# Graph layer on one core: the type-sorted order of the nodes found with one-hot products instead of a scatter to DRAM, and bias rows spread by loads

**Profile.** One profiled execution on the slowest core, in us unless ns is written; L12 is line 12 of the kernel. 1 busy time (PEld: TensorE's weight loads), 2 busy tenths in 40 slices (PEclk: granted clock), 3 DMA queues, 4 the chain that ended last, 5 costly groups with the idle time before them and its releaser, 6 DMA issues. The chain is left out here.

```text
span 1174.3 us, 18437 instructions
## 1 busy us (share of the span) xinstructions
PE 951.5 (81%) x5419; PEld 673.6 (57%) x5419; DVE 783.2 (67%) x1624; ACT 592.6 (50%) x1546; POOL 663.8 (57%) x814
## 2 busy tenths in 40 slices
PE   7877899999984877887877787788757746999996
PEld 4665577777652444444444444444437735888885
DVE  3743466665634888888888888888839838665244
ACT  2543687878633666666666666666621112222220
POOL 2742455655557777777777777777706548552000
PEclk9989999999995888888888888888858877999998
DMA  9541232323337777777777777777617342110003
GB/s 289 104 70 37 83 123 97 117 104 116 106 140 222 231 237 239 232 228 236 238 237 231 236 234 236 239 237 237 211 59 243 106 118 74 55 32 1 1 1 110
DMA packets 94383, 180.41 MB, mean 154 GB/s; under 512 B 15915, under 2 KB 63026, under 8 KB 94282
## 3 DMA queue, kind: packets, MB, share of 16 engines
q0 software_dynamic: 39728, 129.90, 35.8%
q1 hardware_dynamic: 51233, 46.01, 12.9%
q10 hardware_dynamic: 3320, 3.30, 1.6%
HBM read 145.06 MB, written 34.09 MB: 153 GB/s over the span
## 5 line engine op out<-in xcount | busy, mean ns | idle before, releaser
L1313 POOL DMA_INDIRECT big<-kv_scratch,src_i x392 | 370.8, 946 | 125.6 <-issue 118.1
L1470 PE MATMUL ps<-big,edge 128*64 128x256 f32 x784 | 136.5, 479 | 32.2 <-DVE big L1613 17.7
L1554 DVE TENSOR_TENSOR big<-big,ps 128x1024 f32<-128x1024 f32 x98 | 119.2, 1216 | 63.8 <-DMA big<-kv_scratch,src_i 63.8
L1456 PE MATMUL ps<-edge 64*128 64x256 f32 x784 | 150.2, 515 | 4.5 <-DMA edge<-q_scratch 4.5
L1561 DVE TENSOR_REDUCE ps<-big 128x32 f32<-128x1024 f32 x98 | 119.4, 1218 | 0.1
L1456 PEld LDWEIGHTS ps<-edge 64*128 64x128 f32 x784 | 88.7, 244 | 49.8 <-issue 36.3
L1613 DVE TENSOR_TENSOR big<-big,ps 128x1024 f32<-128x1024 f32 x98 | 114.7, 1210 | 0.0
L1470 PEld LDWEIGHTS ps<-big,edge 128*64 128x64 f32 x784 | 61.8, 165 | 84.3 <-issue 39.2
L1377 ACT ACTIVATE edge<-edge 128x64 f32<-128x64 f32 x392 | 102.9, 334 | 0.0
L2000 PE MATMUL ps<-big 128*128 128x256 f32 (+1 forms) x416 | 92.7, 378 | 2.2 <-ACT big L1918 2.2
L2009 PE MATMUL ps<-big 128*128 128x256 f32 x400 | 89.1, 380 | 0.0
(11 more groups left out here) (342 smaller groups left out, 1933.0 us busy)
## 6 DMA issues: line engine op xcount, KB each, us to landing
edge<-q_scratch SPq DMA_DIRECT2D x196, 64.0 KB
big<-kv_scratch,src_i POOLq DMA_INDIRECT x392
big<-in_x SPq DMA_DIRECT2D x8, 640.0 KB, 7.4
agg_scratch<-big SPq DMA_DIRECT2D x16, 252.0 KB
xn_scratch<-big ACTq DMA_DIRECT2D x5, 640.0 KB
mix_scratch<-big SPq DMA_DIRECT2D x25, 128.0 KB, 1.7
edge<-mix_scratch SPq DMA_DIRECT2D x1, 3200.0 KB, 12.0
big<-xn_scratch SPq DMA_DIRECT2D x25, 128.0 KB, 2.0
```

The costliest lines, as they stand in the source:

```text
L1313: pool.indirect_dma_start(kv[:, s, k, :], None, kv_d[0:N, :], bass.IndirectOffsetOnAxis(ap=src_i[:, e:e + 1], axis=0)).then_inc(got[s], 16)
L1456: ins = pe.matmul(qr_ps[g % 2][:, (2 * hg + k) * D:(2 * hg + k + 1) * D], ohT[64 * hg:64 * hg + 64, g % 2, k * P:(k + 1) * P], qwin[64 * h ...
L1470: ins = pe.matmul(sum_ps[64 * hg:64 * hg + 64, :], oneh[:, s, k, hg * 64:hg * 64 + 64], kv[:, s, 2 * hg + k, D:2 * D], start=(k == 0), sto ...
L1554: dve.tensor_tensor(k_rows, k_rows, qr_ps[g % 2].rearrange("p (k d) -> p k d", d=D), ALU.mult).then_inc(pr, 1)
```

**Timings so far.**

- median of 3 runs: 1176.2 us (1175.22 to 1176.23)
- the profiled execution: 1176.04 us, span 1174.3 us
- mean granted TensorE clock: 0.883 of full speed
- busy: PE, DVE, ACT, POOL: 951.5, 783.2, 592.6, 663.8 us
- moved by DMA: 180.41 MB

**Reference program.**

```python
xn = layernorm(x)
# edge part: projection by the type of the node (6 types), attention by the type of the edge (3 types)
K = (xn @ Wk[type] + bk[type]);  Q = (xn @ Wq[type] + bq[type]);  V = (xn @ Wv[type] + bv[type])
w = softmax over all edges of one edge type of (K[src] Wa[t]) . Q[dst] * relation_pri[t] / sqrt(32)
gnn = layernorm(segment_sum(w * (V[src] Wm[t]), dst) + xn) * ln_g + ln_b
# mix part: linear attention over the nodes, then a two-layer net
k = elu(xn Wk'^T) + 1;  q = elu(xn Wq'^T) + 1;  kv = k^T v;  t = q kv / (q . sum(k))
mix = layernorm(net(layernorm(t + xn)) + layernorm(t + xn))
x = x + gnn + mix
x = x + ffn(layernorm(x)) on the selected half of the nodes, + layernorm(x)
```

**Patch.** The slot of each node (`pos_f`) is split into a slot tile and a lane. GpSimd writes bf16 masks for each node tile: which lane, and which slot tile, the latter twice, once times the tile's number plus one and once times the partition's number. 25 products on PE, summed in one PSUM tile and placed at tile 11 of the key pass, then give the node number of every slot; slots that no node has get a padding row. The scratch, its scatter and its read-back are gone. DVE finds the ranks ahead of the key pass and not behind its first tile. The biases, four vectors and the priorities are loaded straight into all partitions through ACT's queue, which waits for the first part of `x`; the vectors of the closing stages are loaded in the same way by SyncE's queue, in the loop over the slot tiles. The products and copies that spread them are gone.

```diff
...
+        lane_of = edge.take(NT, P // 2).rearrange("p a b -> p (a b)").bitcast(BF16).rearrange("p (t m) -> p t m", m=P)
+        slot_of_node = edge.take(NT, NS).rearrange("p a b -> p (a b)").bitcast(BF16).rearrange("p (t m) -> p t m", m=2 * NS)
+        edge.reset(tab_at)
...
+        mix_vecs = ["L0_mix_b2", "L0_mix_ln2_g", "L0_mix_ln2_b", "L0_gnn_ln_b"]
+        mix_vecs += [name for name in vec_names if name in ("L0_mix_ln1_g", "L0_mix_ln1_b")]
+        late_vecs = [name for name in vec_names if name not in mix_vecs]
+        N_BIAS, N_LATE = 2 * NTY + len(mix_vecs) + 1, len(late_vecs) + 3
...
-                    if j == 1:
-                        sp.wait_ge(s_const2, 1)
-                        sp.dma_start(perm_d.rearrange("(j p) o -> j (p o)", p=P), perm_i[0:NS, :]).then_inc(s_pinit, 16)
...
+                    if t.t == 2:
+                        for name in late_vecs:
+                            sp.dma_start(vecs[name][:, :], a[name].rearrange("(r d) -> r d", r=1).to_broadcast([P, D])
+                                         ).then_inc(s_late, 16)
+                        sp.dma_start(wr[:, :], a["L0_ffn_wr"].rearrange("(r d) o -> r (d o)", r=1).to_broadcast([P, D])
+                                     ).then_inc(s_late, 16)
+                        sp.dma_start(br[:, :], a["L0_ffn_br"].rearrange("(r d) -> r d", r=1).to_broadcast([P, 1])
+                                     ).then_inc(s_late, 16)
+                        sp.dma_start(fb1[:, :], a["ffn_b1_cols"]).then_inc(s_late, 16)
...
-                def scatter(t):
-                    n = P if t < NT - 1 else LAST
-                    pool.indirect_dma_start(perm_d[:, :], bass.IndirectOffsetOnAxis(ap=pos_i[0:n, t:t + 1], axis=0),
-                                            node_i[0:n, t:t + 1], None).then_inc(s_scat, 16)
+                def mark_slots(t):
+
+                    pool.tensor_scalar(lane_of[:, t, :], lanes, lane_f[:, t:t + 1], None, ALU.is_equal)
+                    pool.tensor_scalar(slot_of_node[:, t, 0:NS], slot_j, tile_f[:, t:t + 1], float(t + 1), ALU.is_equal, ALU.mult)
+                    return pool.tensor_scalar(slot_of_node[:, t, NS:2 * NS], slot_j, tile_f[:, t:t + 1], iota_p[:, 0:1],
+                                              ALU.is_equal, ALU.mult)
...
-                pool.wait_ge(s_pinit, 16)
-                scatter(0)
+                mark_slots(0)
+                mark_slots(1)
                 inverse_deviations(1)
-                for t in range(1, 6):
-                    scatter(t)
+                for t in range(2, 8):
+                    mark_slots(t)
                 inverse_deviations(2)
-                for t in range(6, 11):
-                    scatter(t)
+                for t in range(8, 14):
+                    mark_slots(t)
                 inverse_deviations(3)
-                for t in range(11, NT):
-                    scatter(t)
-                pool.wait_ge(s_scat, 16 * NT)
-                pool.dma_start(perm_i[0:NS, :], perm_d.rearrange("(j p) o -> j (p o)", p=P)).then_inc(s_pback, 16)
+                for t in range(14, NT):
+                    ins = mark_slots(t)
+                ins.then_inc(s_marked, 1)
...
             def _(act):
+                act.wait_ge(s_xc[0], 16)
                 for n, name in enumerate(("L0_gnn_bk", "L0_gnn_bv")):
-                    act.dma_start(bias_rows[0:NTY, n * D:(n + 1) * D], a[name][:, :]).then_inc(s_rows, 16)
-                for n, name in enumerate(vec_names):
-                    act.dma_start(vec_rows[n:n + 1, :], a[name].rearrange("(r d) -> r d", r=1)).then_inc(s_rows, 16)
-                n = len(vec_names)
-                act.dma_start(vec_rows[n:n + 1, :], a["L0_ffn_wr"].rearrange("(r d) o -> r (d o)", r=1)).then_inc(s_rows, 16)
-                act.dma_start(vec_rows[n + 1:n + 2, 0:TH], a["L0_gnn_relation_pri"].rearrange("(r t) h -> r (t h)", r=1)
-                              ).then_inc(s_rows, 16)
-                for y in range(NTY):
-                    act.wait_ge(s_spread, y + 1)
-                    act.activation(kv_bias[:, y, :], ps[y][:, :], ACT.Copy).then_inc(s_kept, 1)
-                for n, v in enumerate([vecs[name] for name in vec_names] + [wr]):
-                    act.wait_ge(s_spread, NTY + n + 1)
-                    act.activation(v[:, :], ps[n % NTY][:, 0:D], ACT.Copy).then_inc(s_kept, 1)
-                act.wait_ge(s_spread, N_ROWS + NTY - 2)
-                act.activation(pri[:, :], ps[(n + 1) % NTY][:, 0:TH], ACT.Copy).then_inc(s_kept, 1)
+                    for y in range(NTY):
+                        act.dma_start(kv_bias[:, y, n * D:(n + 1) * D], a[name][y:y + 1, :].to_broadcast([P, D])
+                                      ).then_inc(s_bias, 16)
+                for name in mix_vecs:
+                    act.dma_start(vecs[name][:, :], a[name].rearrange("(r d) -> r d", r=1).to_broadcast([P, D])
+                                  ).then_inc(s_bias, 16)
+                act.dma_start(pri[:, :], a["L0_gnn_relation_pri"].rearrange("(r t) h -> r (t h)", r=1).to_broadcast([P, TH])
+                              ).then_inc(s_bias, 16)
...
-                def spread_bias(first, end):
-                    for y in range(first, end):
-                        pe.matmul(ps[y][:, :], ident[0:NTY, y:y + 1].to_broadcast([NTY, P]), bias_rows[0:NTY, :],
-                                  start=True, stop=True).then_inc(s_spread, 1)
-
-                pe.wait_ge(s_rows, 16 * N_ROWS)
-                spread_bias(0, NTY)
-                nv = len(vec_names) + 1
-                for n in range(nv):
-                    pe.wait_ge(s_kept, n + 1)
-                    pe.matmul(ps[n % NTY][:, 0:D], ident[0:nv, n:n + 1].to_broadcast([nv, P]), vec_rows[0:nv, :],
-                              start=True, stop=True).then_inc(s_spread, 1)
-                pe.wait_ge(s_kept, nv + 1)
-                pe.matmul(ps[nv % NTY][:, 0:TH], ident[0:nv + 1, nv:nv + 1].to_broadcast([nv + 1, P]), vec_rows[0:nv + 1, 0:TH],
-                          start=True, stop=True).then_inc(s_spread, 1)
-                pe.wait_ge(s_kept, NTY + nv + 1)
...
-                    if t == 20:
-                        pe.wait_ge(s_permf, 1)
-                        pe.wait_ge(s_edge, 4)
-                        pe.transpose(ps[7][:, 0:NS], perm_f[0:NS, :], ident[0:NS, 0:NS]).then_inc(s_permT, 1)
+                    if t == 11:
+                        pe.wait_ge(s_marked, 1)
+                        for j in range(NT):
+                            n = P if j < NT - 1 else LAST
+                            ins = pe.matmul(ps[4][:, 0:2 * NS], lane_of[0:n, j, :], slot_of_node[0:n, j, :],
+                                            start=(j == 0), stop=(j == NT - 1))
+                        ins.then_inc(s_permT, 1)
...
-                    dve.tensor_copy(pos_i, pos_f).then_inc(s_pos, 1)
+                    c(dve.tensor_copy(tile_i, pos_f))
+                    c(dve.tensor_scalar(lane_i, tile_i, P - 1, None, ALU.bitwise_and))
+                    c(dve.tensor_scalar(tile_i, tile_i, 7, None, ALU.arith_shift_right))
+                    dve.tensor_copy(lane_f, lane_i)
+                    c(dve.tensor_copy(tile_f, tile_i))
+                    dve.sem_inc(s_pos, 1)
...
                 def slots():
+
+                    c(dve.tensor_scalar(pad_f, slot_j, float(P), iota_p[:, 0:1], ALU.mult, ALU.add))
+                    c(dve.tensor_scalar(pad_f, pad_f, float(NP + P), None, ALU.add))
                     dve.wait_ge(s_permT, 1)
-                    c(dve.tensor_copy(to_i, ps[7][:, 0:NS]))
-                    c(dve.tensor_scalar(from_i, ps[7][:, 0:NS], float(N - 1), None, ALU.min))
+                    c(dve.scalar_tensor_tensor(empty_f, ps[4][:, 0:NS], 0.0, pad_f, ALU.is_equal, ALU.mult))
+                    c(dve.tensor_copy(slot_f, ps[4][:, NS:2 * NS]))
+                    c(dve.scalar_tensor_tensor(slot_f, ps[4][:, 0:NS], float(P), slot_f, ALU.mult, ALU.add))
+                    c(dve.tensor_tensor(slot_f, slot_f, empty_f, ALU.add))
+                    c(dve.tensor_scalar(to_i, slot_f, float(-P), None, ALU.add))
+                    c(dve.tensor_scalar(from_i, slot_f, float(-P), float(N - 1), ALU.add, ALU.min))
                     dve.sem_inc(s_perm, 1)
 
                 def scaled_blocks():
-                    dve.wait_ge(s_kept, NTY + len(vec_names) + 2)
+                    dve.wait_ge(s_bias, 16 * N_BIAS)
...
+                positions()
                 for t in range(NT):
                     at_least(dve, acc_done, t - 1)
                     dve.wait_ge(exp_done, t + 1)
                     dve.scalar_tensor_tensor(kf[:, t % 2, :], ps[2 + t % 2][:, 0:D], 0.0, kexp[:, t % 2, :], ALU.max, ALU.add
                                              ).then_inc(kf_done, 1)
                     if t == 0:
-                        positions()
                         statistics(1)
...
+                    if t == 15:
+                        slots()
```

(46 more changed lines are left out.)

**Outcome.** Change in run time: +0.44%.

The change makes the kernel slower: 1181.88 us (1177.02 to 1185.54, 42 runs) against 1176.4 us (1173.89 to 1182.75, 42 runs) on the same chips, ratio 1.0044, 95% interval [1.0036, 1.0052]. The forecast was 1163 us. In the profiled executions the span went from 1174.3 to 1179.3 us.

What follows compares the result with a forecast made beforehand. Until the key pass ends, a chain of PE, ACT and DVE steps bounds the kernel and everything later waits for it. Terms: 12 + 8 - 2.5 - 1 - 3 - 1 = 12.5 us sooner; forecast 1163 us, range 1155 to 1171.

Steps and rivals of the forecast that it cites:

- Head: Start of the key pass: PE can start at about 15 us, second key product kept at 22 against 34.38; 12 us gained.
- Wait at tile 11: Key pass, tile 11: PE, there at 45 us, waits for GpSimd's 75 masks, done near 48; costs 3 us.
- Middle: Middle of the key pass: PE's 5.8 us wait for slots from DRAM and slow products behind it go; 8 us gained.
- The 25 products: Key pass, on PE: 25 short bf16 products are added; costs 2.5 us.
- The edges held back by 1 us: Opening: the spread loads bring about 2 MB more, which may hold edges back; costs 1 us.
- The other side: Opening and tile 11: full queues delay ACT, x, edges; masks at twice the price hold PE 20 us more; 1183 us, slower 0.05.

**Why the prediction was wrong.**

The main cause of the slower kernel is one wait: PE stands at tile 11 of the key pass for 17.7 us, until GpSimd has written the last of 75 masks. With the products that need the masks moved to tile 20, and the slots worked out behind them, the wait is gone and the kernel takes 1163.0 us (0.9866 of the kernel before) where the changed kernel takes 1181.9 (1.0044).

The step that failed is a term of the sum, the wait for the masks. The prediction priced the masks from a 128x128 conversion of GpSimd at 0.29 us, took 0.8 us for the three masks of a tile, had them done near 48 us and PE, at tile 11 from 45 us, waiting 3 us. They took 1.6 us a tile (0.61, 0.41 and 0.50 us and the gaps), were done at 67.9 us, and PE, which began the key product of tile 11 at 49.2, waited 17.7. The masks are compares against a column of scalars and no conversions; a conversion of 30 columns took 0.21 us on GpSimd in the kernel before, a mask of 30 columns 0.41 in the changed one. From 0.61 us at 128 and 0.41 at 30 columns, my estimate is 2 ns a column and 0.35 us for each instruction, although the two differ in their operations as well. By it most of the price is paid per instruction. A closer row stood in the trace of the kernel before: GpSimd's TENSOR_SCALAR on 128x5 took 0.27 us.

The Trainium skill, page GPSIMD Engine Reference, section "Performance versus the Vector engine", sets two software dispatch hops and a slower loop per element against DVE, and measures a ratio of 1.96 for an addition of two tensors of 2048 columns. The ratio of this case is near it, for another operation and far fewer columns: the 128-column mask took 0.61 us on GpSimd and, in a kernel that makes the lane masks on DVE, 0.286 there.

Point by point:

- Head (the start of the pass), 12 us forecast: right. PE starts to turn tiles at 13.4 us and not 25.7, and the second key product is kept (DVE begins the step that finishes the keys) 11.2 us sooner. ACT could not copy before 17.3 us, since it issued its loads until 16.0 and then loaded a table of 1.28 us; the early ranks fill that time on DVE.
- On the way to tile 11 part of it is lost, which the prediction did not have: the inverse deviations that ACT needs to normalise the rows of later tiles stand behind masks in GpSimd's order, ACT waits 7.0 us for them, and at tile 11 the pass is 6.8 us ahead (kept at 52.0 and not 58.9). With the deviations sooner, and the products at tile 20, that wait fell to 1.6 us and the pass was 10.8 us ahead at tile 11.
- Wait at tile 11, 3 us forecast: wrong, 17.7 us. Between the key products of tiles 11 and 12 the changed kernel loses 19.9 us on the one before (tile 12 kept at 73.9 us and not 60.8, from 6.8 ahead to 13.1 behind).
- Middle, 8 us forecast: right. From there to the state copy (ACT's copy of the summed products at the end of the pass) it takes 28.4 us where it took 35.8, for the wait of 5.8 us at tile 20 and the slow products behind it are gone. The sum is 6.8 - 19.9 + 7.4 = -5.7 us, the state copy at 102.33 and not 96.64, and the stages behind only move.
- The 25 products, 2.5 us forecast: 1.5 us at the lower clock, 1.0 us with the products at tile 20, at the higher. The edges held back by 1 us: no sign, DVE's conversion of the edges starts without a wait at 29.42 us, 11.2 us sooner than before.
- The other side, "ACT hangs in its issues and x and edges come late, while masks at twice my price hold PE": its second half is what happened, at nearly its time (1183 forecast, 1181.9 measured). Part of that is luck: the wait grew by 14.7 us and not by 20, and 5 us of the head start had gone on the way to tile 11, which this side did not have. Of its first half only ACT's part happened, and it cost little: ACT issued its loads until 16.0 us, and PE waited 3.2 us for its first copy, while x and the edges were not late. With the scatter put back and the loads and early ranks kept, the kernel took 1170.9 us, 0.9946 of the one before.

The wait of PE for the list of slots, the start of the state copy and the measured time of each kernel; the ratio is to runs of the kernel before beside it:

| kernel | wait of PE, us | state copy, us | time, us | ratio |
|---|---|---|---|---|
| before | 5.8 at tile 20 | 96.64 | 1176.4 | 1 |
| changed | 17.7 at tile 11 | 102.33 | 1181.9 | 1.0044 |
| lane masks on DVE | 6.5 at tile 11 | 92.10 | 1172.4 | 0.9947 |
| scatter put back, new head kept | 11.0 at tile 20 | 90.84 | 1170.9 | 0.9946 |
| products at tile 20, deviations sooner | 6.1 at tile 20 | 87.44 | 1168.6 | 0.9909 |
| products at tile 20 | none | 83.25 | 1163.0 | 0.9866 |

The time follows the state copy. The wait is not all that sets the copy: the kernel with the scatter waits 11.0 us and is still no slower than the one with the lane masks on DVE, which waits 6.5.

So the head is worth about 6 us with the scatter kept, although PE then waits 11.0 us for the list and not 5.8. The one-hot way is worth some 9 us more than the scatter or costs some 12, by where PE takes it up (-0.8% and +1.0%, from the ratios).

**What to carry to other kernels.**

Price many small instructions on GpSimd by the nearest row of the same kind and width, and by their count, for here, by the estimate above, the fixed part (0.35 us) outweighs the columns. PE held all its work behind the wait, though the turn of the next tile (69.41 us, right behind the products) needed no mask. So ask of each cross-engine wait when its last input is ready, and put it no sooner than that; moving one wait from tile 11 to tile 20 was worth 1.8%. A gain ahead of such a wait is lost in it: with GpSimd's deviations made sooner PE came to the products sooner, waited 6.1 us again, and the kernel took 1168.6 us and not 1163.0.

**What the runs showed of the hardware.**

The low clock outlasted the wait. PE's granted clock was 1.00 until 50 us, 0.91 from there to 56 us, 0.50 in the rest of the wait and 0.50 in the first 3 us of work after it; four products took 1.92 us there and 1.03 elsewhere. So the wait of 17.7 us cost 19.9, the 1.5 us of the products and the slow restart included.

A GpSimd mask was long where DVE was at work. In the changed kernel one mask took 1.25 us where its group's mean is 0.50, while DVE converted 1536 columns:

```profile
29.30 1.25 POOL L546 TENSOR_SCALAR edge<-big 128x30 bf16<-128x30 f32 x1
...
29.42 0.95 DVE L1113 CAST big<-big 128x1536 f32<-128x1536 int32 x1
```

DVE's conversion ends at 30.37 us and the mask at 30.55. The Trainium skill, page SBUF — State Buffer, section "SBUF: two separate sides", says that DVE and GpSimd share a port pair as an exclusive lock, which a DVE instruction in a two-port mode, or with two inputs in SBUF, or a GpSimd instruction holds to its end. This pair of rows agrees with it in that the mask ends only behind the conversion. The page gives the pair to the one that starts first; by the profile's starts that would be the mask, and no run here shows when either took the ports. With the products at tile 20 the same pair of instructions again took 1.25 and 0.95 us, and where DVE worked beside the later masks single ones took up to 1.20 us; the masks ended at 70.5 us and not 67.9.
